# Windowed attention in fp32 parts: earlier first loads, another order of a round, and key parts as whole rows

### Which function is being tuned?

```python
def attn(x, Wq, Wk, Wv, Wf, bf):
    q = (x @ Wq.T).reshape(b, t, 16, 16)
    k, v = x @ Wk.T, x @ Wv.T                      # one head of 16
    logits = einsum('btnh,bsh->bnts', q, k) / 4
    mask = abs(pos[:, None] - pos[None, :]) <= 64
    probs = softmax(where(mask, logits, -1e30))
    return einsum('bnts,bsh->btnh', probs, v).reshape(b, t, 256) @ Wf.T + bf
def ffn(h, W, b, down, up, down_aux, up_aux):
    return h @ W.T + b + h @ (up_aux @ (up @ (down @ down_aux))).T
x = x + attn(layernorm(x), ...)
x = x + ffn(layernorm(x), ...)
```

### What does the change do?

It issues the loads of the first two tiles one or two transfers a step in steps 7 to 14; it lays `k_scratch` out with the parts outermost, stored in three transfers a tile and loaded in one run a row; and it reorders the rounds: the result is normalized ahead of the maxima on VectorE, transposed (`ntp`) and copied (`onT`) earlier, the output projection goes ahead of the fifth batch of scores and into the other half of a bank of `pvbank`, and ScalarE's query copy follows the last exponential.

```diff
--- before.py
+++ after.py
@@ -56,7 +56,7 @@
 SCALE = HD ** -0.5
 DDIM, UDIM, RANK = 100, 50, 4
 
-S_DMAS = 2
+S_DMAS = 1 + PARTS
 Q_DMAS = 6
 K_DMAS = 7
 
@@ -86,7 +86,7 @@
 def build(nc, x, wq_t, wkv_t, wf_t, bf_rows, wffn_t, b_rows, down_t, up_t, down_aux, up_aux_t,
           edge_row, query_rows, key_rows, rest_rows, own_group, mean_rows, ident, ident_b, out):
     q_scr = nc.dram_tensor("q_scratch", (TILES, P, PARTS * FC, TILE), BF16, kind="Internal").ap()
-    k_scr = nc.dram_tensor("k_scratch", (KV, BATCH * KB, PARTS, P), BF16, kind="Internal").ap()
+    k_scr = nc.dram_tensor("k_scratch", (PARTS, KV, BATCH * KB * P), BF16, kind="Internal").ap()
     v_scr = nc.dram_tensor("v_scratch", (BATCH * LP, VW), F32, kind="Internal").ap()
 
     ctx = ExitStack()
@@ -168,6 +168,7 @@
         qbank = ctx.enter_context(nc.psum_tensor("qbank", [P, FC, 512], F32))
         pvbank = ctx.enter_context(nc.psum_tensor("pvbank", [P, 2, 512], F32))
         wbank = pvbank[:, 0]
+        wfbank = pvbank[:, 0, 256:512]
         sbank, tbank, trbank, dbank = bank[0:2], bank[2:4], qbank[:, 0], qbank[:, 1]
 
         s_early = sem("s_early")
@@ -275,8 +276,9 @@
 
                 sp.wait_ge(s_zero, 1)
                 for at in (0, KB - 1):
-                    sp.dma_start(k_scr[0:HD].rearrange("r (b l) a t -> r b l (a t)", b=BATCH)[:, :, at],
-                                 zero[0:HD].bitcast(BF16)).then_inc(s_halo, 16)
+                    for a in range(PARTS):
+                        sp.dma_start(k_scr[a, 0:HD].rearrange("r (b l) -> r b l", b=BATCH)[:, :, at * P:(at + 1) * P],
+                                     zero[0:HD, 0:BATCH * P // 2].bitcast(BF16)).then_inc(s_halo, 16)
                 for at in (0, WINDOW + SEQ):
                     sp.dma_start(v_scr.rearrange("(b l) c -> l b c", b=BATCH)[at:at + WINDOW],
                                  zero[0:WINDOW, 0:BATCH * VW]).then_inc(s_halo, 16)
@@ -291,9 +293,10 @@
                     sp.dma_start(q_scr[bass.ds(pj, 1)].rearrange("o p m t -> p (o m t)"),
                                  qp[:, u].rearrange("p a c t -> p (a c t)")).then_inc(s_stq[u], 16)
                     wait(sp, s_k3, pj + 1)
-                    at = pj * BPT + (pj * TILE // SEQ) * (KB - BPS) + 1
-                    sp.dma_start(k_scr[:, bass.ds(at, TJ)].rearrange("r j a t -> j r (a t)"),
-                                 kp[:, u].rearrange("p a t -> p (a t)")).then_inc(s_stq[u], 16)
+                    at = pj * TILE + (pj * TILE // SEQ) * (KB - BPS) * P + P
+                    for a in range(PARTS):
+                        sp.dma_start(k_scr[a, :, bass.ds(at, TILE)].rearrange("r (j t) -> j r t", j=TJ),
+                                     kp[:, u, a]).then_inc(s_stq[u], 16)
                 if there(vt, TILES):
                     wait(sp, s_vn, vt + 1)
                     at = vt * TILE + (vt * TILE // SEQ) * (LP - SEQ) + WINDOW
@@ -326,8 +329,8 @@
 
                     wait(sp, s_kc, BPT * (t - 1) + 1)
                     for copy, part in enumerate(K_PART):
-                        sp.dma_start(kt[copy:KROWS:Q_DMAS, par].bitcast(BF16).rearrange("d (j t) -> d j t", t=P),
-                                     k_scr[0:HD, bass.ds(at, TJ + 2), part]).then_inc(s_k, 16)
+                        sp.dma_start(kt[copy:KROWS:Q_DMAS, par].bitcast(BF16),
+                                     k_scr[part, 0:HD, bass.ds(at * P, KT)]).then_inc(s_k, 16)
                     sp.dma_start(kt[KROWS:KEDGE, par].bitcast(BF16), edge_row[:, bass.ds(at * P, KT)]
                                  ).then_inc(s_k, 16)
 
@@ -370,18 +373,17 @@
 
             def first_tiles(s):
 
-                if s == 10:
-                    sp.wait_ge(s_halo, 16 * 4)
+                if s == 7:
+                    sp.wait_ge(s_halo, 16 * (2 + 2 * PARTS))
                     for i in range(3):
                         sp.wait_ge(s_stq[i], 16 * S_DMAS)
-                if s in (10, 11):
-                    q_load(0, 0, s - 10, s - 9)
-                elif s in (12, 13):
-                    q_load(0, 0, 2 * (s - 11), 2 * (s - 10))
-                elif s in (14, 15):
-                    q_load(1, 1, 2 * (s - 14), 2 * (s - 13))
-                if s == 13:
                     k_load(0, 0)
+                elif 8 <= s < 11:
+                    q_load(0, 0, 2 * (s - 8), 2 * (s - 7))
+                elif 11 <= s < 14:
+                    q_load(1, 1, 2 * (s - 11), 2 * (s - 10))
+                elif s == 14:
+                    k_load(1, 1)
 
             for s in range(-2, TILES):
                 p1(s, s % SLOTS)
@@ -391,11 +393,9 @@
                     for dst, src in masks[RING * (s - 1):RING * s]:
                         sp.dma_start(dst, src).then_inc(s_mask, 16)
                 first_tiles(s)
-            loads(0, 0)
-            q_load(1, 1, 4, Q_DMAS)
             for i in range(2):
                 sp.wait_ge(s_stv[i], 16)
-            k_load(1, 1)
+            loads(0, 0)
             loads(1, 1)
             p1(TILES, 0)
             sp.wait_ge(s_mask, 16 * len(masks))
@@ -521,6 +521,9 @@
                 wait(pe, s_v[u % RING], 16 * (n // RING + 1))
                 for a in range(2):
                     wait(pe, s_ot, n)
+                    if a == 0:
+
+                        wait(pe, s_x2, n)
                     wait(pe, s_ex, STU * n + 2 * (a + 1))
                     for k in range(HG):
                         g = HG * a + k
@@ -548,12 +551,12 @@
                     if there(c, BLOCKS):
                         scores_t(c, uc, j)
 
+                if there(b, BLOCKS):
+                    times_v(b, ub)
+                    times_rest(b, ub)
                 if there(n, BLOCKS):
                     wait(pe, s_qs, n + 1)
                     wait(pe, s_kc, n + 1)
-                if there(b, BLOCKS):
-                    times_v(b, ub)
-                    times_rest(b, ub)
                 s(0)
                 if there(e, BLOCKS):
                     wait(pe, s_x2, e + 1)
@@ -572,12 +575,10 @@
                                  idb[:]).then_inc(s_mtp, 1)
                 if there(e, BLOCKS):
                     wait(pe, s_x2T, e + 1)
+                    wait(pe, s_yl, e)
                     for k in range(FC):
                         mm = pe.matmul(dbank[:, 0:WIDTH], x2T[:, k], wcen[:, k], start=(k == 0), stop=(k == FC - 1))
                     mm.then_inc(s_ffn, 1)
-                s(2)
-                st(2)
-                st(3)
                 if there(b, BLOCKS):
                     wait(pe, s_on, b + 1)
                     wait(pe, s_mt, seen(b + 3))
@@ -585,14 +586,18 @@
                     for k in range(FC):
                         mm = pe.transpose(trbank[:, k * P:(k + 1) * P], on[:, k], idf[:])
                     mm.then_inc(s_ntp, 1)
+                s(2)
+                st(2)
+                st(3)
                 s(3)
-                s(4)
                 if there(b, BLOCKS):
                     wait(pe, s_onT, b + 1)
-                    wait(pe, s_yl, b)
+                    wait(pe, s_x2, b)
                     for k in range(FC):
-                        mm = pe.matmul(dbank[:, 0:WIDTH], onT[:, k], wf[:, k], start=(k == 0), stop=(k == FC - 1))
+                        mm = pe.matmul(wfbank, onT[:, k], wf[:, k], start=(k == 0),
+                                       stop=(k == FC - 1))
                     mm.then_inc(s_wf, 1)
+                s(4)
                 s(5)
                 st(4)
 
@@ -673,23 +678,23 @@
                     wait(act, s_m[(u - 3) % RING], 16 * ((m - 2) // RING + 1))
                     act.copy(mt[:, (u - 1) % 2], trbank[0:PARTS * UNITS, 0:P // 2].bitcast(BF16)).then_inc(s_mt, 1)
                 ex(1)
+                if there(b, BLOCKS):
+                    wait(act, s_ntp, b + 1)
+                    wait(act, s_wf, b)
+                    act.copy(onT[:].rearrange("p h (g q) -> p g h q", q=GQ),
+                             trbank[:, 0:WIDTH].rearrange("p (g h q) -> p g h q", h=2, q=GQ)).then_inc(s_onT, 1)
                 if there(e, BLOCKS):
                     wait(act, s_ffn, e + 1)
                     wait(act, s_rs2, e + 1)
                     wait(act, s_ob, e - 1)
                     act.mul(yl[:, u % 2], dbank[:, 0:WIDTH], rs2[:, u % 2:u % 2 + 1]).then_inc(s_yl, 1)
                 ex(2)
-                if there(b, BLOCKS):
-                    wait(act, s_ntp, b + 1)
-                    wait(act, s_wf, b)
-                    act.copy(onT[:].rearrange("p h (g q) -> p g h q", q=GQ),
-                             trbank[:, 0:WIDTH].rearrange("p (g h q) -> p g h q", h=2, q=GQ)).then_inc(s_onT, 1)
                 ex(3)
+                ex(4)
                 if there(a, BLOCKS):
                     wait(act, s_qin, 16 * Q_DMAS * (a // BPT + 1))
                     wait(act, s_stp, STU * (a - 3))
                     act.copy(qs[0:KROWS, ua % RING], q_rows(ua % BPT, ua // BPT % 2)).then_inc(s_qs, 1)
```

(12 more changed lines are left out.)

### What did one profiled run look like?

One profiled execution on the slowest core, in us unless ns is written; L12 is line 12 of the kernel. 1 busy time (PEld: TensorE's weight loads), 2 busy tenths in 40 slices (PEclk: granted clock), 3 DMA queues, 4 the chain that ended last, 5 costly groups with the idle time before them and its releaser, 6 DMA issues.

```text
span 565.1 us, 16742 instructions
## 1 busy us (share of the span) xinstructions
PE 521.1 (92%) x4700; PEld 334.3 (59%) x4700; DVE 421.4 (75%) x1116; ACT 359.4 (64%) x786; POOL 389.3 (69%) x852
## 2 busy tenths in 40 slices
PE   3999999339999999999999999999999999999995
PEld 2455555125666666666666666666666666666663
DVE  6888896436777777778787777877887877777852
ACT  1566777215766766666677767666676777766762
POOL 1567777424777777777777777777777777777763
PEclk9999999758999999999999999999999999999999
DMA  7499988684645665755555565655656566572211
GB/s 227 165 256 296 286 266 282 202 180 78 130 99 129 135 141 107 151 120 122 127 114 131 112 133 111 140 134 110 142 125 136 120 122 145 126 147 62 61 32 38
DMA packets 144898, 81.09 MB, mean 143 GB/s; under 512 B 101818, under 2 KB 130272, under 8 KB 144864
## 3 DMA queue, kind: packets, MB, share of 16 engines
q1 hardware_dynamic: 144864, 80.69, 59.9%
HBM read 56.12 MB, written 23.76 MB: 141 GB/s over the span
## 4 chain that ended last, share of the span: by engine, by line
PE 63%; issue 11%; ACT 9%; SPq 6%; POOL 6%; DMA 2%; DVE 2%; ACTq 0%; POOLq 0%; DVEq 0%
PE qbank L594 12%; PE pvbank L527 10%; PE bank L491 8%; PE qbank L576 7%; PE pvbank L535 7%; PE bank L510 6%; PE bank L516 4%; ACT onT L685 4%; PE qbank L421 3%; SPq L329 3%; POOL qp L840 2%; PE qbank L562 2%; ACT pm L653 2%; POOL rs L831 2%; DMA qs<-mt 1%
## 5 line engine op out<-in xcount | busy, mean ns | idle before, releaser
L777 DVE TENSOR_REDUCE mx<-bank 128x3 f32<-128x432 f32 (+1 forms) x384 | 199.6, 547 | 49.8 <-PE bank L491 49.4
L653 ACT ACTIVATE pm<-bank 128x512 f32<-128x512 f32 x256 | 153.6, 601 | 20.8 <-PE bank L510 15.2
L491 PE MATMUL bank<-kg,qs 113*128 113x144 bf16 x1024 | 122.0, 231 | 9.8 <-POOL ke L855 6.5
L491 PEld LDWEIGHTS bank<-kg,qs 113*128 113x128 bf16 x1024 | 79.8, 99 | 48.4 <-issue 29.0
L669 ACT COPY x2T<-qbank 128x256 f32<-128x256 f32 x64 | 23.9, 373 | 111.9 <-PE qbank L562 111.9
L510 PE MATMUL bank<-qs,kg 116*128 116x256 bf16 x512 | 78.3, 274 | 8.9 <-DMA qs<-mt 8.5
L784 DVE STREAM_TRANSPOSE ot<-pvbank 128x512 f32<-128x512 f32 x64 | 45.9, 717 | 46.1 <-PE pvbank L535 46.1
L594 PE MATMUL qbank<-wf,onT 128*128 128x256 f32 x256 | 72.4, 405 | 7.6 <-ACT onT L685 1.9
L867 POOL TENSOR_TENSOR mp<-mx,zero 128x16 bf16<-128x16 f32 x64 | 14.2, 222 | 90.9 <-DVE mx L777 90.9
L527 PE MATMUL pvbank<-pm,vm 128*32 128x256 f32 x1024 | 69.3, 389 | 1.4 <-issue 1.4
L576 PE MATMUL qbank<-wcen,x2T 128*128 128x256 f32 x256 | 69.3, 393 | 0.9 <-ACT x2T L669 0.9
(11 more groups left out here) (76 smaller groups left out, 799.8 us busy)
## 6 DMA issues: line engine op xcount, KB each, us to landing
qin<-q_scratch SPq DMA_DIRECT2D x96, 256.0 KB, 4.0
q_scratch<-qp SPq DMA_DIRECT2D x16, 768.0 KB
vm<-v_scratch SPq DMA_DIRECT2D x64, 144.0 KB, 3.5
xt<-in_x SPq DMA_DIRECT2D x16, 512.0 KB, 4.9
xr<-in_x SPq DMA_DIRECT2D x32, 256.0 KB, 4.1
out_y<-ob SPq DMA_DIRECT2D x32, 256.0 KB, 2.6
kt<-k_scratch SPq DMA_DIRECT2D x96, 24.0 KB
k_scratch<-kp SPq DMA_DIRECT2D x16, 96.0 KB
```

Of the source, the lines that this page charges most:

```text
L491: mm = pe.matmul(tile[:, (i - first) * GWIN:(i - first + 1) * GWIN], qs[0:KMASK, u % RING, g, 8 * hp:8 * hp + 8].rearrange("k h q -> k (h ...
L653: act.activation(pm[:, par, 2 * j:2 * j + 2].rearrange("p g c -> p (g c)"), tile[:, :], ACT.Exp, scale=SCALE).then_inc(s_ex, 1)
L777: dve.tensor_reduce(mx[:, u % 2, first:past], sbank[j % 2][:, 0:(past - first) * GWIN].rearrange("p (k c) -> p k c", c=GWIN), AX.X, ALU.ma ...
```

### What were the times without the change?

| | |
|---|---|
| measured time, 3 runs | 565.43 us (564.45 to 566.16) |
| profiled execution, its span | 566.99 us, 565.1 us |
| TensorE matmul busy | 521.1 us (92%) |
| VectorE, ScalarE, GpSimd busy | 421.4, 359.4, 389.3 us |
| DMA packets | 144898, of which 101818 under 512 B |

### What happened to the run time?

Slower: a run takes 1.0% more time than it did.

The changed kernel takes 571.44 us (571.41 to 572.06, four runs), against 565.46 us for the kernel before in the same comparison: ratio 1.0104, interval 1.0084 to 1.0124. It is 6 us slower, and the time lies outside the range.

The account below looks back on a forecast made before the run. It saw two limits: waits on late loads between the stages, and a chain of waits in each steady round. 565 - 16 - 3 - 12 + 3 = 537 us, 8 in 10 between 521 and 551.

Parts of the forecast that it names:

- the hole between the stages: Between projection stage and first full rounds, TensorE busy 11.14 of 29 us; loads issued in steps 7 to 14 save 16 us.
- the clock: Granted clock of 0.63 from 98 to 127 us, between projection stage and first full rounds; 3 us more taken off.
- the order of the rounds: Steady rounds: transposing earlier hides the copy, 0.3 us less 0.1 for the query copy; 0.2 x 60 rounds = 12 us.
- the moved bytes: Projection stage, DMA share already 0.83: four more query loads (1 MB at 258 GB/s, 4 us) move in, +3 us.
- both waits: Before the first full rounds: scores wait 6.47 us for the key copy, transposed scores 8.10 for the maxima; should nearly go.
- the detour of 0.91 us: Each steady round, exponential to output projection, through issue and the 0.38 us copy; only about 0.6 us of TensorE's work fits beside.
- the way to be slower: Loads delay x tiles in seven steps and earlier normalization holds back the maxima: 575 us; slower given 0.04.
- maxima held back by 0.4 us a round: In the rounds, the earlier normalization on VectorE delays the maxima by 0.4 us each; part of the 575 us slower case.

### Why was the prediction wrong?

**The main cause.** The change is slower because of the key parts' new layout, and in it because of the stores: three stores a tile take 3.34 us of SyncE's in-order queue in a step where one took 0.55, and the load of the next x tile stands behind them. With the layout alone the kernel took 573.39 us against 565.78 (ratio 1.0136); with everything but the layout it took 560.96, so the layout costs 10.5 us within the change. With the key stores put behind the x load, and all else of the change kept, it took 563.48 instead of 571.44: this edit alone, which also shortens the stores' issues (to 1.8 us in most steps), gives 8.0 us back.

**Where the stores cost time.** Three stores fit into a step by themselves: with the layout alone, steps 7 to 10 of the first stage took 5.3 to 5.4 us, as before, with the queue issuing for 4.2 to 5.0 us of them. What lost time were the steps in which the queue issues other loads too. In step 3 of the changed kernel, with four loads of mask rows, it issued for 7.04 of 7.27 us (5.15 of 6.06 before), the next x tile came 3.29 us late, and steps 4 to 6 took 6.1 to 6.5 us (5.3 to 5.6 before). In steps 7 to 11, with the early loads, it issued for 6.3 to 8.4 us of steps of 6.5 to 8.8 us. This is read from the traces; no run took the mask loads away.

**The step that failed first: a cost left out.** The sum of the prediction took 16 us off for the hole between the stages, 3 for the clock and 12 for the order of the rounds, and added 3 for the moved bytes. No term of it was the three key stores that stand in the diff; they were put at nothing without a reason, and the layout cost 10.5 us. The prediction counted bytes on the DMA engines and looked at SyncE only inside the hole. From 41 to 57 us, a stretch without early loads, the two traces show which of the two mattered, first before and then after (window, us, busy time of TensorE's matmuls, its weight loads, VectorE, ScalarE and GpSimd, granted clock, DMA share, GB/s):

```profile
41.00:57.00 16.00, 16.00 (x105) 8.77 (x104) 14.17 (x49) 11.64 (x28) 11.53 (x15) 1.00 0.96 286
```

```profile
41.00:57.00 16.00, 13.53 (x80) 7.01 (x77) 11.04 (x43) 9.44 (x22) 8.75 (x12) 1.00 0.74 217
```

The DMA engines became less busy (0.74 against 0.96) while TensorE lost 2.5 us: they were not too full, their work came late. Later, from 63 to 98 us, an x load took 5.0 us from issue to landing (median), and 5.3 before the change: the loads were not slower either, they were issued later.

Adding up the queue's issues would have shown it ahead. Before the change they fill 5.15 of 6.06 us of step 3, and two more issues of at least 0.55 us each do not fit there. In another step the stores take 2.10 us, the x load about 0.4 and the early key load 4.2, which is more than 5.3 us even before the two issues are added.

The Trainium skill, DMA: Bandwidth & Descriptors, section Issuing engines are not separate DMA queues, says that the time an engine takes to initiate a DMA is usually small beside the DMA itself. For the x load the trace agrees (0.4 us of issue, 4.6 us to landing); but the issues of one queue add up, and the three key stores took 3.34 us of a step of 6.3 us. The Trainium skill, DMA: Bandwidth & Descriptors, section Specifications, gives 512 B as the least transfer for line rate, with a read-modify-write below it. The new stores write runs of 256 B (128 bf16) where the old ones wrote 768 B, so this would be the rival cause. The run with the stores behind the x load kept those writes and got 8.0 of the 10.5 us back, so at most about 2.5 us are left for it. In steps 8 to 11 of that run the queue issued for 5.7 to 6.9 us of steps of 5.9 to 7.0 us, while an x load took 5.4 us to landing (5.3 before the change), so its trace points at the queue for these too.

**The layout is not the whole miss.** From 537 to 571.4 us are 34 us. The layout is 10.5 of them, the hole with the clock and the moved bytes 14.5 (16 forecast, 1.5 measured), and the order of the rounds 8.7 (12 forecast, 3.3 measured). Without the layout the kernel took 560.96 us, which is still outside 521 to 551.

**The hole: right in the waits, wrong in the worth.** The prediction took 16 us for it and 3 us for the clock, less 3 us for the moved bytes. With the old layout and the new order, the early loads were worth 562.5 - 561.0 = 1.5 us, and the intervals of the two runs overlap. Without them, 28.3 us pass from the query store of step 13 to the first transposed scores (96.01 to 124.31), with them 20.2 us (102.10 to 122.34): 8.1 us gained in the hole, 6.1 us given back in the steps before it. What the early loads cost in those steps was sized too small: x tiles came 7.2 us late in all. In step 7 the key load made the queue issue for 6.71 of 7.56 us at a DMA share of 0.59. From 82 to 96 us the DMA share was 1.00, and an x load took 6.9 us to landing where it took 5.3. Issuing the loads behind the next x load changed nothing (561.05 us). Whether full DMA engines or the long key load in the queue cost more stays open: no run moved fewer bytes or issued the key load in pieces.

**The hole did not close either.** The prediction said that both waits should nearly go. The wait of the first scores did (6.47 to 0.55 us). The wait of the transposed scores stayed at 6.86 us of 8.10. The maxima for it waited 7.3 us for their transfer to be issued, from 123.83 to 131.12: 1.9 us for the rest of the second key load, which still stood ahead of them, and the rest for the last stores of the first stage, three-part now, and the first loads of the second. Moving that key load behind the first maxima cut the maxima's wait for the queue from 5.5 to 2.9 us in the kernel with one key store. The granted clock still fell to its lower level: it was 0.50 of 2.4 GHz from 122 to 133 us, and TensorE was idle from 127 to 133.

**The round order: right in sign, a quarter in size.** 0.2 us a round was forecast, 12 us in all; alone it gave 3.3 us, 0.05 us a round by the two traces. A steady round of the kernel after in its chain of waits:

```profile
301.92 1.01 PE qbank L580 x4
302.93 0.22 PE qbank L587 x2
303.15 0.19 PE bank L491 x3
303.34 0.44 PE bank L510 x4
303.78 0.19 PE bank L491 x3
303.97 0.91 PE pvbank L597 x4
304.88 0.25 PE bank L491 x4
305.13 0.33 PE bank L516 x8
305.47 0.13 issue
305.60 1.07 PE pvbank L530 x16
```

The copy of the transposed result, which the output projection (L597) had waited for, is off the chain, and the projection takes 0.91 us where it took 1.13. But the detour of 0.91 us through this copy was nearly full of work: the second pair of transposed scores (half of the 0.44), the transposition (0.22) and two batches of scores (0.19 each) make 0.82, not the 0.6 that was counted. And a part came back: 0.13 us of issue ahead of the value products (L530), 1.07 us for those (0.97 before), 1.01 us for the linear layer (0.92 before). In the 400 steady us TensorE stood idle 5.7 us ahead of the output projection before and no longer does, but 8.8 us ahead of the value products, where it was 1.4. The change lets the value products wait for the sum in the shared bank; the profile puts 1.7 of the 8.8 us to it and names nothing for the rest, and no run took that wait alone. The Trainium skill, Trainium Kernel Development and Optimization, section Performance Expectations, calls matmul busy time a bad metric for how close a kernel is to its roofline. No run here tests that, but TensorE's 98% in the steady rounds before hid little slack: 8.15 of 400 us were idle, and the order gave 3.3 us in all.

**The forecast of the way to be slower** had late x tiles in it, and they came (13.3 us of waits from 15 to 100 us), but it gave them to the moved loads; with the layout alone and no load moved the kernel was already 7.6 us slower. Its other part, maxima held back by 0.4 us a round, did not come: the rounds became 0.05 us shorter. That its 575 us lie near the 571.44 measured is luck.

The parts, in the order in which they were added: the round order alone 565.8 to 562.5 us, the early loads with it to 561.0, the layout on top to 571.4. The early loads alone, and the layout and the order without them, were not run.

### What carries over to other kernels?

Count the issues of an in-order DMA queue as work of an engine: add up what they take in each step, with every other load that the step issues, and ask what stands behind them. A transfer that feeds the pipeline goes ahead of stores that nobody awaits; here that edit was worth 8 us. Moving transfers out of a stall gains only what the steps that receive them do not lose; here 8.1 us were gained and 6.1 given back.

### What did the runs show of the hardware that was not expected?

The issue of one and the same kind of transfer took very different times. A key store of 32 KB took 0.55 us when it came first of three and up to 2.07 us later in the row; the value store took 1.21 us behind one key store of 96 KB and 0.47 us behind three of 32 KB. Issued behind the x load, the same three key stores together took 1.8 us in most steps and not 3.34. The key loads did not gain from the layout: six of them took 3.80 and 3.79 us with six short runs a row, and 3.85 and 4.40 us with one run a row (3.75 and 3.69 with the layout alone).
